# Guessed inverses on ScalarE, the roots' Newton step on GpSimd, all Q and K scaling on VectorE

**Profile.** The page is one execution under the profiler, slowest core; times in us unless marked ns, Lnnn a source line. Parts: engine busy times, 40 slices in busy tenths (PEclk is TensorE's granted clock), DMA queues, the critical chain, the costliest instruction groups (busy, mean ns, idle before and its releaser), DMA issues.

```text
span 1287.7 us, 24533 instructions
## 1 busy us (share of the span) xinstructions
PE 1107.4 (86%) x8291; PEld 854.8 (66%) x8291; DVE 1049.3 (81%) x1959; ACT 625.8 (49%) x1000; POOL 564.7 (44%) x507
## 2 busy tenths in 40 slices
PE   4689999999999999999999999999975036999996
PEld 3457676767767676767767676767754025898896
DVE  8688988888898988888888989888885884776773
ACT  4445555556465655555464655555440103444531
POOL 2465544444453544454454545454451202344333
PEclk9799999999999999999999999999997556999998
DMA  5000000000101000000001000000002203454322
GB/s 171 9 1 18 18 18 17 16 16 16 33 0 33 16 16 16 16 16 16 16 16 33 15 18 16 16 16 16 9 18 111 74 1 108 115 155 126 98 34 33
DMA packets 32277, 48.50 MB, mean 38 GB/s; under 512 B 7920, under 2 KB 28528, under 8 KB 30960
## 3 DMA queue, kind: packets, MB, share of 16 engines
q1 hardware_dynamic: 26096, 39.49, 9.4%
q0 software_dynamic: 6144, 8.52, 3.6%
HBM read 35.29 MB, written 12.71 MB: 37 GB/s over the span
## 4 chain that ended last, share of the span: by engine, by line
PE 62%; DVE 23%; issue 8%; POOL 3%; ACT 2%; DMA 2%; DVEq 0%; SPq 0%; ACTq 0%; POOLq 0%
PE ch L450 10%; PE ch L451 9%; PE ch L452 9%; PE av L1287 8%; PE sc L1312 7%; DVE rec L1140 4%; PE sc L1303 4%; PE av L1291 3%; PE pq L1265 3%; DVE qn L824 3%; PE mx L1323 2%; DVE var L1182 2%; POOL out L547 2%; DVE hit L704 1%; DVE oT L1142 1%
## 5 line engine op out<-in xcount | busy, mean ns | idle before, releaser
L916 POOL TENSOR_TENSOR qk_lo<-qkT,qk_hi 128x512 fp32r<-128x512 f32 x128 | 165.3, 1292 | 272.8 <-ACT qk_hi L982 272.8
L1140 DVE RECIPROCAL rec<-av 128x256 f32<-128x256 f32 x128 | 224.5, 1754 | 45.4 <-PE av L1291 44.9
L994 ACT ACTIVATE prob<-sc 128x1024 f32<-128x1024 f32 x128 | 131.5, 1027 | 237.5 <-PE sc L1312 237.5
L911 POOL TENSOR_TENSOR prob_sum<-prob 128x512 f32<-128x512 f32 x128 | 165.2, 1291 | 141.6 <-ACT prob L994 141.6
L450 PE MATMUL ch<-w_hi,hT_lo 128*128 128x512 f32 x384 | 174.0, 453 | 7.1 <-DVE w_lo L1062 7.0
L1287 PE MATMUL av<-prob,V 128*64 128x256 f32 x1024 | 141.0, 396 | 43.7 <-DVE oT L1142 41.6
L1162 DVE TENSOR_REDUCE m<-mx 128x4 bf16<-128x1024 f32 x128 | 155.4, 1214 | 0.0
L451 PE MATMUL ch<-w_lo,hT_hi 128*128 128x512 f32 x384 | 153.8, 401 | 0.0
L452 PE MATMUL ch<-w_hi,hT_hi 128*128 128x512 f32 x384 | 152.9, 398 | 0.0
L1287 PEld LDWEIGHTS av<-prob,V 128*64 128x64 f32 x1024 | 65.6, 137 | 101.4 <-issue 81.3
L1098 DVE TENSOR_REDUCE ssum<-sq 128x8 f32<-128x512 f32 x128 | 84.8, 680 | 55.2 <-ACT sq L961 53.4
(11 more groups left out here) (195 smaller groups left out, 2760.2 us busy)
## 6 DMA issues: line engine op xcount, KB each, us to landing
fcw<-experts SPq DMA_DIRECT2D x8, 2048.0 KB
x_sb<-x SPq DMA_DIRECT2D x16, 256.0 KB, 2.7
xr_sb<-x SPq DMA_DIRECT2D x16, 256.0 KB, 2.8
out<-tok SPq DMA_DIRECT2D x16, 256.0 KB, 2.2
rows_dram<-xh SPq DMA_DIRECT2D x16, 256.0 KB, 2.2
prob<-w_qkvT SPq DMA_DIRECT2D x2, 512.0 KB, 7.9
qn<-w_qkvT SPq DMA_DIRECT2D x2, 512.0 KB, 8.5
V<-w_qkvT SPq DMA_DIRECT2D x2, 512.0 KB, 8.2
```

The costliest lines, as they stand in the source:

```text
L911: nc.gpsimd.tensor_tensor(prob_sum[(hp - 1) % 2][:, :, :], pr[:, :, 0, :], pr[:, :, 1, :], ALU.add).then_inc(prob_summed, 1)
L916: nc.gpsimd.tensor_tensor(qk_lo[par][:, :], qkT[par][:, :], qk_hi[par][:, :].bitcast(F32), ALU.subtract).then_inc(lo_ready, 1)
L994: nc.scalar.activation(prob[hp % 2][:, :], sc[:, :], ACT.Exp, scale=HD ** -0.5).then_inc(prob_ready, 1)
L1140: chain(nc.vector.reciprocal(rec[:, :], av[:, N:2 * N]))
```

**Timings so far.**

- time, median of 3 runs: 1283.15 us (1282.36 to 1286.84)
- time of the profiled execution: 1289.48 us, span 1287.7 us
- TensorE busy: 1107.4 us, 86%
- VectorE busy: 1049.3 us, 81%
- ScalarE busy: 625.8 us, 49%
- GpSimd busy: 564.7 us, 44%
- chain that ended last: TensorE 62%, VectorE 23%, issue 8%

**Task.**

```python
shift = silu(t) @ W_ada.T + b_ada
h = _ln(x, ln1_g, ln1_b) + shift
qkv = (h @ Wqkv.T).reshape(b, n, 3, 16, 64)
q = _ln(qkv[:, :, 0].transpose(0, 2, 1, 3), qn_g, qn_b)
k = _ln(qkv[:, :, 1].transpose(0, 2, 1, 3), kn_g, kn_b)
v = qkv[:, :, 2].transpose(0, 2, 1, 3)
attn = softmax(einsum('bhnd,bhmd->bhnm', q, k) / sqrt(64), axis=-1)
o = einsum('bhnm,bhmd->bhnd', attn, v).transpose(0, 2, 1, 3).reshape(b, n, 1024)
x = x + o @ Wout.T
tok = x.reshape(-1, 256)
gate = softmax(tok @ Wgate.T, axis=-1)
vals, idx = top_k(gate.T, 4096 // 8)          # each of 8 experts takes 512 tokens
g = _ln(tok[idx_flat], mlp_g, mlp_b).reshape(512, 8, 256)
y = gelu(einsum('ked,ehd->keh', g, fc1s) + b1s)
y = (einsum('keh,edh->ked', y, fc2s) + b2s) * w[..., None]
tok = tok.at[idx_flat].add(y.reshape(-1, 256))
```

**Change tried.** The reciprocal of the row sums on VectorE is replaced by exp(-ln s) on ScalarE, refined on VectorE: the error s·r is written back to PSUM, and the output becomes (s·r - 2)·(o·r), its negative; the later addition of x is a subtraction. ScalarE makes the high part of that output. The roots are guessed by ScalarE as exp(-0.5 ln v) and take one Newton step on GpSimd in place of three on VectorE. All four chunks of Q and K are scaled on VectorE, in slots 2 and 6 instead of 1 and 5. Input rows are loaded and normalised half a batch earlier. ScalarE's table is loaded once by hand ahead of the batches, and the silu uses exp.

```diff
 # GpSimd
-                    if hp == 1 and cur:
-                        normalise(0, 0)
-                    if hp == 5 and nxt:
-                        normalise(4, 0)
+                    if (hp == 1 and cur) or (hp == 5 and (nxt or prv) and not (isinstance(b, int) and b == B)):
+                        refine(b, hp - 1)
...
+            def refine(b, hp, extra=0):
+                count = through("newton", b, hp) + extra
+                n = NH + 4
+                dst, v, y, a = rstd[1 if hp == 0 else 0][:, 0:n], var[:, 0:n], guess[:, 0:n], na[:, 0:n]
+                need(guess_ready, count)
+                nc.gpsimd.tensor_tensor(a, y, y, ALU.mult).then_inc(pool_step, 1)
+                need(pool_step, count * 3 - 2)
+                nc.gpsimd.tensor_tensor(a, a, v, ALU.mult).then_inc(pool_step, 1)
+                need(pool_step, count * 3 - 1)
+                nc.gpsimd.tensor_tensor(a, three_halves[:, 0:n], a, ALU.subtract).then_inc(pool_step, 1)
+                need(pool_step, count * 3)
...
+                nc.gpsimd.tensor_tensor(dst, a, y, ALU.mult).then_inc(rstd_ready, 1)
 # ScalarE
+            def power_guess(b, hp, extra=0):
...
+                nc.scalar.activation(log_var[:, 0:n], var[:, 0:n], ACT.Ln, scale=2.0).then_inc(log_var_done, 1)
+                need(log_var_done, count)
+                nc.scalar.activation(guess[:, 0:n], log_var[:, 0:n], ACT.Exp, scale=-0.5).then_inc(guess_ready, 1)
+            nc.scalar.preload_act_table_set("natural_log_exp_and_others")
...
+                    if (cur and hp > 0) or (hp == 0 and prv):
+                        need(attended, u)
+                        need(divided, u - 1)
+                        nc.scalar.activation(log_sum[:, :], av[:, N:2 * N], ACT.Ln).then_inc(log_done, 1)
+                        need(log_done, u)
+                        nc.scalar.activation(rec[:, :], log_sum[:, :], ACT.Exp, scale=-1.0).then_inc(inverse_ready, 1)
                     if cur:
                         need(scored, u + 1)
                         need(attended, u - 1)
                         nc.scalar.activation(prob[hp % 2][:, :], sc[:, :], ACT.Exp, scale=HD ** -0.5).then_inc(prob_ready, 1)
+                    if (cur and hp > 0) or (hp == 0 and prv):
+                        need(divided, u)
...
+                        nc.scalar.activation(o_hi[:, (hp - 1) % UNITS, :], oT[(hp - 1) % 2][:, :], ACT.Copy).then_inc(o_hi_ready, 1)
 # VectorE, in the order of a slot
-                        chain(nc.vector.reciprocal(rec[:, :], av[:, N:2 * N]))
-                        nc.vector.tensor_tensor(o[:, :], av[:, 0:N], rec[:, :], ALU.mult).then_inc(divided, 1)
-                        nc.vector.tensor_copy(o_hi[:, (hp - 1) % UNITS, :], o[:, :]).then_inc(normed, 1)
+                        need(inverse_ready, u)
+                        nc.vector.tensor_tensor(av[:, N:2 * N], av[:, N:2 * N], rec[:, :], ALU.mult).then_inc(error_done, 1)
+                        nc.vector.tensor_tensor(o_raw[:, :], av[:, 0:N], rec[:, :], ALU.mult).then_inc(rough_done, 1)
+                        nc.vector.scalar_tensor_tensor(o[:, :], av[:, N:2 * N], 2.0, o_raw[:, :], ALU.subtract, ALU.mult).then_inc(divided, 1)
...
                         nc.vector.tensor_reduce(m[(hp + 1) % 2][:, :], mx[:, :].rearrange("p (a j) -> p a j", a=4),
                                                 AX.X, ALU.max).then_inc(max_ready, 1)
...
+                    if (hp == 2 and cur) or (hp == 6 and nxt):
+                        g = b * 2 + (1 if hp == 2 else 2)
+                        need(rstd_ready, through("newton", b, hp - 2))
+                        need(qk_transposed, (g - 1) * GU)
+                        for c in range(4):
+                            ins = times_rstd(1 if hp == 2 else 0, c)
+                        ins.then_inc(qn_ready, 1)
...
-                    if (hp == 1 and cur) or (hp == 5 and nxt):
-                        for c in range(POOL_CHUNKS, 4):
-                            ins = times_rstd(nc.vector, 1 if hp == 1 else 0, c)
-                        ins.then_inc(qn_ready, 1)
...
-                        rsqrt(chain, NH + at + 2, rstd[1 if hp == 0 else 0])
```

More of the change, by code:

```diff
@@ L49 @@
 UNROLLED = 4
-NEWTON = 3
-FIRST_LOOPED, LAST_LOOPED = 2, B - 2
+FIRST_LOOPED, LAST_LOOPED = 2, B - 3
 CHUNKS = {(7, 0): ("q", 0), (7, 1): ("k", 0), (0, 0): ("q", 1), (0, 1): ("k", 1), (1, 0): ("v", 0), (1, 1): ("v", 1),
@@ L95, in make_counts @@
                 hit("chunk", b, key)
-        for hp, live in ((0, cur or nxt), (4, nxt or prv)):
+        for hp, live in ((0, cur or b < 0), (4, nxt or prv)):
             if live:
@@ L139, in slot_bank, with has_second, xh_before, rows_before @@
     return COUNTS["bank", b if isinstance(b, int) else FIRST_LOOPED, key]
+def has_second(b):
+    return not isinstance(b, int) or b + 2 < B
+def xh_before(b, hp):
+    if hp == 0:
+        return 0
+    return min(b + 2, B) if isinstance(b, int) else b + 2
+def rows_before(b, hp):
+    if hp == 0:
+        return 0
+    return b - 1
 class Need:
@@ L160, in over_batches @@
         batch(b, cur=True, nxt=True, prv=True)
+    batch(B - 2, cur=True, nxt=True, prv=True)
     batch(B - 1, cur=True, nxt=False, prv=True)
@@ L205, in build @@
         var = sb("var", [P, NH + 4])
-        var_half = sb("var_half", [P, NH + 4], I32)
-        ny = sb("ny", [P, NH + 4])
+        log_var = sb("log_var", [P, NH + 4])
+        guess = sb("guess", [P, NH + 4])
+        three_halves = sb("three_halves", [P, NH + 4])
         na = sb("na", [P, NH + 4])
@@ L248, in build @@
         prob_sum = [sb(f"prob_sum{i}", [P, 2, N]) for i in range(2)]
+        log_sum = sb("log_sum", [P, N])
         rec = sb("rec", [P, N])
+        o_raw = sb("o_raw", [P, N])
         oT = [sb(f"oT{i}", [P, N]) for i in range(2)]
@@ L332, in build @@
         consts_ready = sem("consts_ready")
-        tanh_done = sem("tanh_done")
+        cond_exp_done = sem("cond_exp_done")
         silu_ready = sem("silu_ready")
@@ L350, in build @@
         attended = sem("attended")
-        normed = sem("normed")
+        o_hi_ready = sem("o_hi_ready")
         divided = sem("divided")
-        qn_pool_ready = sem("qn_pool_ready")
         lo_ready = sem("lo_ready")
@@ L361, in build @@
         chunk_summed = sem("chunk_summed")
+        var_ready = sem("var_ready")
+        log_var_done = sem("log_var_done")
+        guess_ready = sem("guess_ready")
         rstd_ready = sem("rstd_ready")
+        log_done = sem("log_done")
+        inverse_ready = sem("inverse_ready")
+        error_done = sem("error_done")
+        rough_done = sem("rough_done")
         hT_split = sem("hT_split")
@@ L367, in build @@
         dve_step = sem("dve_step")
+        pool_step = sem("pool_step")
         free_sem = {"act": act_read, "dve": dve_read}
@@ L516, in phase23_sync, with phase23_pool @@
                 expert(i * 2 + 1, 1)
-        def phase23_pool(pool):
+        def phase23_pool(pool, refine):
             w1, w2 = raw_w(0)
@@ L524, in phase23_pool @@
             nc.gpsimd.tensor_tensor(flat(w2_lo[0]), w2, flat(w2_hi[0]).bitcast(F32), ALU.subtract).then_inc(first_w2_lo_ready, 1)
+            refine(B - 1, 4, 1)
             pool.wait_ge(index_ready, 1)
@@ L554, in phase23_pool, with phase23_scalar @@
             pool.wait_ge(scattered, 16 * KT * E)
-        def phase23_scalar(act):
+        def phase23_scalar(act, power_guess):
             act.wait_ge(logits_ready, 1)
@@ L579, in phase23_scalar @@
             split_w2(0)
+            power_guess(B - 1, 4, 1)
             act.wait_ge(first_transposed, 1)
@@ L816, in phase23_vector, with times_rstd @@
             over_experts(dve, expert)
-        POOL_CHUNKS = 1
-        def times_rstd(eng, par, c):
+        def times_rstd(par, c):
             r = rstd[par][:, c * 8:(c + 1) * 8].rearrange("p (h o) -> p h o", o=1).to_broadcast([P, 8, HD])
-            return eng.tensor_tensor(qn[par][:, c, :].rearrange("p (h d) -> p h d", d=HD),
+            return nc.vector.tensor_tensor(qn[par][:, c, :].rearrange("p (h d) -> p h d", d=HD),
                                      raw[:, c, :].rearrange("p (h d) -> p h d", d=HD), r, ALU.mult)
@@ L830, in batch @@
             def batch(b, cur, nxt, prv):
[L831 to L834, removed]
+                if has_second(b):
+                    need(xh_ready, b + 2)
+                    sp.dma_start(x_sb[:, :, :], x[bass.ds(b + 2, 1)].rearrange("o (t p) d -> p (o t) d", p=P)
+                                 if not isinstance(b, int) else x[b + 2].rearrange("(t p) d -> p t d", p=P)).then_inc(x_in, 16)
                 if prv:
@@ L871, in _ @@
             need = Need(pool)
+            def refine(b, hp, extra=0):
[9 more added lines that the diff above has]
+                need(pool_step, count * 3)
+                need(qn_ready, b * 2 + (0 if hp == 0 else 1))
+                need(xh_ready, xh_before(b, hp))
+                need(xh2_ready, rows_before(b, hp) + extra)
```

(129 more changed lines are left out.)

**Effect.** Slower: a run takes 10.9% more time than it did.

The changed kernel takes 1423.76 us (median of 4 runs, 1423.59 to 1427.2), the kernel before 1284.45 us beside it (median of 4): a ratio of 1.109, 95% interval 1.1062 to 1.1118, 139 us slower.

The account below looks back on a forecast made before the run. The prediction took TensorE to bound the attention batches: new pauses and low clock cost 200 us in 16 batches, less 65 us given back, +130 us. It forecast 1410 us, range 1365 to 1455.

Parts of the forecast that it names:

- TensorE bounds the batches: In the attention batches TensorE is the limit, busy 66.75 of 70 us; VectorE's relief elsewhere buys nothing.
- TensorE would wait ahead of slot 3: Before slot 3's transposes, TensorE waits for maximum, four scalings and divisions: 3.9 us at least, about 5 us.
- slot 7 would wait some 4.3 us behind the gate matmul: In slot 6 the logit copy, maximum and scaling follow the gate matmul, costing some 4.3 us.
- each pause is followed by 1.7 us of low clock: After each TensorE pause at slots 3 and 7, a low granted clock costs an estimated 1.7 us.
- the rest of the change gives back at most about 65 us: Removing TensorE's waits for VectorE's oT returns at most 41.6 us, plus some 25 us of clock.
- The sum: Both pauses with low clock: about 12.5 us a batch, 200 us in 16; less 65 us, +130 us.
- The other side: Lighter VectorE runs ahead, hiding pauses at slots 3 and 7; 65 us come out, about 1220 us; faster 6%.

**Why the prediction came out near the time, and what it mis-sized.**

The main cause of the slowdown is the place of the scaling of Q and K. A batch has eight slots, one for a pair of heads, and TensorE begins slots 3 and 7 with transposes of newly scaled rows. The change scales them at the end of VectorE's work in slots 2 and 6, so TensorE stands still ahead of slots 3 and 7 (148.0 us of waits, 12.5 us before the change) and then works at a low clock. With the scaling alone put back into slots 1 and 5, the changed kernel took 1218.15 us instead of 1423.76, a gain of 205.6 us; with that move alone made in the kernel before, it took 1470.4 us instead of 1285.1. Both directions show it.

- That TensorE bounds the batches, so that VectorE's relief counts only where TensorE waits: right. VectorE lost 284 us of work, and with the scaling put back TensorE was busy 69.86 of 70 us at full clock.
- That TensorE would wait ahead of slot 3 for the maximum, the division and four scalings, about 5 us: right in mechanism and size, 4.99 us in most batches.
- That slot 7 would wait some 4.3 us behind the gate matmul: the mechanism was right, the size a little high, 3.95 us. In the kernel before with the scaling moved alone, three chunks instead of four, it was 3.35 us in two batches of three and 4.40 in the third.
- That each pause is followed by 1.7 us of low clock: too small. That term was read from a pause of 2.21 us in the kernel before; these pauses are longer, four 2 us stretches in and behind one have a granted clock of 0.72, 0.50, 0.50 and 0.58 where there three had 0.93, 0.50 and 0.72, and the slots take 2.2 us more than without the pause. Over the whole run the loss beside the pauses was 66.4 of 205.6 us.
- That the rest of the change gives back at most about 65 us: right in size. With the scaling put back, the kernel is 67 us faster than the one before (1218.15 against 1285.1). TensorE's 41.6 us of waits for VectorE's attention output are gone, and its busy time is 19.3 us less (1107.4 to 1088.1). The parts of the change behind this were not tried one by one.
- The sum was 12.5 us a batch, 200 us in 16, less 65, given as +130 us; its terms (5, 4.3 and twice 1.7 us) make 12.7, 203 and +138. Measured were 205.6 less 67, +139. The pauses came to 139.2 us where these terms make 149, and the loss beside them to 66.4 us where they make 54. The two errors nearly cancelled, so that the total lies so near is in part luck.
- The other side, 1220 us if VectorE ran far enough ahead to hide the pauses, did not come. VectorE had time to spare, but in its program the scaling stands behind the division and the maximum of the same slot: in slot 2 of one batch it sat idle 1.28 us until ScalarE's inverse of the row sums came, and began the division only at 536.34 us, when TensorE's pause, which ended at 541.22, had begun. The 1218.15 us with the scaling put back show that this was the right price for a change without the pauses.

A simple repair in the same slots, the scaling ahead of the maximum, brought nothing (1421.31 us): the four scalings then ran beside GpSimd's work and took 3.59 us ahead of slot 3 and 3.55 ahead of slot 7 instead of 2.49, and the pause ahead of slot 7, 0.56 us shorter, only put more work into the same stretch of low clock. A batch took 68.27 us either way.

**What to carry to other kernels.**

When work moves later on an engine that has time to spare, ask what the engine that bounds the stage does first with the output: if its program wants it at the head of the next slot, the whole tail of the giver's slot becomes a pause. Price a pause with the clock behind it, here about half as much again, and do not expect a slightly shorter pause to return its full length. A change of several parts can hide a gain of 67 us behind one part that costs 205.6 us; doing the suspected part alone in the old kernel, and undoing it alone in the new one, separates them.

**What the runs showed of the hardware.**

- A VectorE scaling of 128x512 with both inputs in SBUF took 1.78 us beside a GpSimd sum of 1.26 us and about 0.68 us otherwise; over the batches between 400 and 800 us the mean went from 686 to 951 ns with nothing but the order changed. A maximum that reads PSUM took 1.22 us beside the same sum.
- A logarithm and an exponential on ScalarE, 0.37 and 0.42 us for 128x256, and three VectorE passes of 0.41 to 0.43 us stand in for a VectorE reciprocal of 1.75 us and a multiply of 0.42 us.
- Behind a pause, the stretch of low clock kept its place in time when the work began 0.74 us earlier, and the batch kept its 68.27 us: a pause cut from 3.95 to 3.39 us gave nothing back.
